# Attention loop: projections and shift row in the odd score banks, and the last layer norm of each batch inside the loop

## What was changed

The projection of k moves from `g_ps` and the shift row from `m_ps` into the second odd score bank, beside q's in the first odd one. The scores of the last block of a pair, which use both odd banks, therefore wait for the low part of k as well as that of q, and VectorE now takes the low part of k after the third maximum of the pair instead of right after that of q. The output projection moves from the end of the second half of an odd pair to the end of the first half of the following even pair. `finish` is gone: each batch is transposed, normed and stored in steps spread over halves of the following batch, with Ln and Exp in place of a square root and a reciprocal, and with the gamma product and the last sum on GpSimd. The buffer of the values holds three half-batches instead of two batches, and the loop runs for five more pair numbers.

```diff
-        v_sb = sb("v_sb", [P, 2, QT, H * HD])
+        v_sb = sb("v_sb", [P, 3, QT, N])
...
+        rest = sb("rest", [P, 2, QT, D])
+        x_in, y_tok, out_sb = sb("x_in", [P, 2, QT, D]), sb("y_tok", [P, QT, D]), sb("out_sb", [P, 2, QT, D])
+        gamma, beta = sb("gamma", [P, D]), sb("beta", [P, D])
+        stats, mv, rstd = sb("stats", [P, QT, 6]), sb("mv", [P, QT, 2]), sb("rstd", [P, QT])
 
         st_ps, m_ps = psum("st_ps", [P, 4, N]), psum("m_ps", [P, 2, N])
         o_ps, g_ps = psum("o_ps", [P, N]), psum("g_ps", [P, N])
-        spare_ps = st_ps[:, 2]
+        q_ps, k_ps, v_ps, shift_ps, yT_ps = st_ps[:, 2], st_ps[:, 3], st_ps[:, 2], st_ps[:, 3], st_ps[:, 0]
...
+        def finishing(p, after):
+
+            b = (p - after) // NPAIR - 1
+            return b if (p - after) % NPAIR == 0 and 0 <= b < B else None
...
-            return v_sb[:, i // 8 % 2, i % 4, i // 4 % 2 * N:i // 4 % 2 * N + N]
+            return v_sb[:, i // 4 % 3, i % 4]
...
                 if h == 0:
                     pe.wait_ge(q_high, p + 2)
                     pe.wait_ge(k_high, p + 2)
-                    below(pe, shift_ready, p + 1)
                 pe_maxima(pe, p + 1, s)
             if pair_ok(p):
                 if h == 0:
                     pe.wait_ge(q_low, p + 1)
                     pe.wait_ge(k_low, p + 1)
                 below(pe, exp_done, i - 1)
+                if h == 1:
+                    below(pe, y_copied, (p - 3) // NPAIR)
                 pe_scores(pe, p, s)
                 below(pe, exp_done, i)
                 if h == 0:
                     pe.wait_ge(v_ready, min(p + 8, PAIRS))
                 else:
                     pe.wait_ge(q_low, min(p + 3, PAIRS))
+                    pe.wait_ge(k_low, min(p + 3, PAIRS))
                 pe_scores(pe, p, s + 1)
             if pair_ok(p + 1):
                 pe_maxima(pe, p + 1, s + 1)
@@ -376,36 +392,39 @@
                     pe_values_in(pe, done)
             if h == 1 and p % 2 == 0 and pair_ok(p - 1):
                 pe.wait_ge(e_added, 3 * p)
-                pe.wait_ge(k_low, min(p + 3, PAIRS))
                 below(pe, y_added, (p - 2) // 2)
                 for n in range(4):
                     last = nc.tensor.matmul(g_ps[n * Q4:n * Q4 + Q4], ones[:], e_sum[:, (p - 2 + n // 2) % 4, n % 2], start=True, stop=True,
                                             tile_position=(0, n * Q4))
                 last.then_inc(r_mm, 1)
 
+            b = finishing(p, 3)
+            if h == 0 and b is not None:
+                pe.wait_ge(y_added, 4 * b + 4)
+                pe.wait_ge(exp_done, min(i + 1, 4 * PAIRS))
+                for qt in range(QT):
+                    last = nc.tensor.transpose(yT_ps[:, qt * P:qt * P + P], t.yacc[:, b * N + qt * P:b * N + qt * P + P], t.ident[:])
+                last.then_inc(yT_done, 1)
             if h == 0 and pair_ok(p + 2):
-                below(pe, exp_done, 4 * p + 2)
-                project(spare_ps, p + 2, 0).then_inc(q_mm, 1)
+                below(pe, exp_done, i + 2)
+                below(pe, q_low, p + 2)
+                project(q_ps, p + 2, 0).then_inc(q_mm, 1)
                 below(pe, k_low, p + 2)
-                if p % 2 == 0:
-                    below(pe, y_added, (p - 2) // 2)
-                else:
-                    below(pe, r_done, p - 1)
-                project(g_ps[:], p + 2, 1).then_inc(k_mm, 1)
+                project(k_ps, p + 2, 1).then_inc(k_mm, 1)
+            if h == 0 and p % 2 == 0 and pair_ok(p - 4):
+                pe.wait_ge(o_ready, p - 2)
+                for n in range(2):
+                    last = nc.tensor.matmul(g_ps[:], t.wo[:, (p - 4 + n) % NPAIR], o_sb[:, (p - 4 + n) % 4], start=n == 0, stop=n == 1)
+                last.then_inc(wo_mm, 1)
             if h == 1 and pair_ok(p + 1):
+                below(pe, exp_done, i + 2)
+                pe.wait_ge(k_low, min(p + 3, PAIRS))
                 pe.wait_ge(max_done, 4 * p + 8)
                 for qt in range(QT):
-                    last = nc.tensor.transpose(m_ps[:, 0, qt * P:qt * P + P], nmax[:, (p + 1) % 2, qt], t.ident[:])
+                    last = nc.tensor.transpose(shift_ps[:, qt * P:qt * P + P], nmax[:, (p + 1) % 2, qt], t.ident[:])
                 last.then_inc(shift_mm, 1)
             if h == 1 and pair_ok(p) and pair_ok(p + NPAIR):
-                pe.wait_ge(exp_done, i + 2)
-                values(spare_ps, p + NPAIR).then_inc(v_mm, 1)
-            if h == 1 and p % 2 == 1 and pair_ok(p - 2):
-                pe.wait_ge(o_ready, p - 1)
-                pe.wait_ge(k_low, min(p + 3, PAIRS))
-                for n in range(2):
-                    last = nc.tensor.matmul(g_ps[:], t.wo[:, (p - 3 + n) % NPAIR], o_sb[:, (p - 3 + n) % 4], start=n == 0, stop=n == 1)
-                last.then_inc(wo_mm, 1)
+                values(v_ps, p + NPAIR).then_inc(v_mm, 1)
...
+            b = finishing(p, 4)
+            if h == 1 and b is not None:
+                act.wait_ge(var_done, 4 * b + 4)
+                act.wait_ge(consts_set, 6)
+                nc.scalar.activation(rstd[:], mv[:, :, 1], ACT.Ln, bias=eps[:]).then_inc(log_done, 1)
+                act.wait_ge(log_done, b + 1)
+                nc.scalar.activation(rstd[:], rstd[:], ACT.Exp, scale=-0.5).then_inc(rstd_done, 1)
+            b = finishing(p, 3)
+            if h == 0 and b is not None:
+                act.wait_ge(yT_done, b + 1)
+                below(act, normed, b)
+                nc.scalar.activation(y_tok[:].rearrange("p c d -> p (c d)"), yT_ps, ACT.Copy).then_inc(y_copied, 1)
             if h == 0 and pair_ok(p + 2):
                 act.wait_ge(q_mm, p + 3)
                 below(act, st_done, 4 * p)
-                nc.scalar.activation(q_hi[:, (p + 2) % 3], spare_ps, ACT.Identity, bias=t.bias_all[:, 2 * j:2 * j + 1]).then_inc(q_high, 1)
+                nc.scalar.activation(q_hi[:, (p + 2) % 3], q_ps, ACT.Identity, bias=t.bias_all[:, 2 * j:2 * j + 1]).then_inc(q_high, 1)
                 act.wait_ge(k_mm, p + 3)
-                nc.scalar.activation(k_hi[:, (p + 2) % 3], g_ps[:], ACT.Identity, bias=t.bias_all[:, 2 * j + 1:2 * j + 2]).then_inc(k_high, 1)
+                nc.scalar.activation(k_hi[:, (p + 2) % 3], k_ps, ACT.Identity, bias=t.bias_all[:, 2 * j + 1:2 * j + 2]).then_inc(k_high, 1)
             if h == 1 and pair_ok(p + 1):
                 act.wait_ge(shift_mm, p + 2)
                 below(act, st_done, 4 * p)
-                nc.scalar.activation(shift[:, (p + 1) % 2], m_ps[:, 0], ACT.Copy).then_inc(shift_ready, 1)
+                nc.scalar.activation(shift[:, (p + 1) % 2], shift_ps, ACT.Copy).then_inc(shift_ready, 1)
             if h == 1 and pair_ok(p) and pair_ok(p + NPAIR):
                 act.wait_ge(v_mm, p + 9)
-                below(act, pv_done, p // NPAIR * (4 * NPAIR))
-                nc.scalar.activation(v_to(p + NPAIR), spare_ps, ACT.Copy).then_inc(v_ready, 1)
+                below(act, pv_done, p // 4 * 16)
+                nc.scalar.activation(v_to(p + NPAIR), v_ps, ACT.Copy).then_inc(v_ready, 1)
...
+        def dve_low(dve, p, low, high, psum, which, high_ready, low_ready):
+            j = p % NPAIR
+            dve.wait_ge(high_ready, p + 1)
+            nc.vector.scalar_tensor_tensor(low[:, p % 3], psum, t.bias_all[:, 2 * j + which:2 * j + which + 1], high[:, p % 3],
+                                           ALU.add, ALU.subtract).then_inc(low_ready, 1)
+
         def dve_half(dve, p, h):
-            j = (p + 2) % NPAIR
             if pair_ok(p + 1):
                 dve_maxima(dve, p + 1, 2 * h)
             if h == 0 and p % 2 == 1 and pair_ok(p - 2):
                 dve_reciprocal(dve, (p - 3) // 2, 1)
+            if h == 1 and pair_ok(p + 2):
+                dve_low(dve, p + 2, k_lo, k_hi, k_ps, 1, k_high, k_low)
+            if h == 1 and p % 2 == 0 and pair_ok(p - 4):
+                g, b = (p - 4) // 2, (p - 4) // NPAIR
+                dve.wait_ge(wo_mm, g + 1)
+                below(dve, y_added, g)
+                acc = t.yacc[:, b * N:b * N + N]
+                if g % 4 == 0:
+                    nc.vector.scalar_tensor_tensor(acc, g_ps[:], t.out_bias[:, 2:3], acc, ALU.add, ALU.add).then_inc(y_added, 1)
+                else:
+                    nc.vector.tensor_tensor(acc, g_ps[:], acc, ALU.add).then_inc(y_added, 1)
             if pair_ok(p + 1):
                 dve_maxima(dve, p + 1, 2 * h + 1)
             if h == 1 and p % 2 == 0 and pair_ok(p - 1):
                 dve_reciprocal(dve, (p - 2) // 2, 0)
             if h == 0 and pair_ok(p + 2):
-                dve.wait_ge(q_high, p + 3)
-                nc.vector.scalar_tensor_tensor(q_lo[:, (p + 2) % 3], spare_ps, t.bias_all[:, 2 * j:2 * j + 1], q_hi[:, (p + 2) % 3],
-                                               ALU.add, ALU.subtract).then_inc(q_low, 1)
-                dve.wait_ge(k_high, p + 3)
```

(180 more changed lines are left out.)

## What the kernel has to compute

```python
x = L0_attn_x                                    # (8, 512, 128) f32
xn = layernorm(x)
# attention, H=16 heads of HD=64
Q, K, V = xn @ Wq.T + bq, xn @ Wk.T + bk, xn @ Wv.T + bv
w = softmax(einsum('bnhd,bmhd->bhnm', Q, K) * scale)
y = xn + (einsum('bhnm,bmhd->bnhd', w, V) @ Wo.T + bo)
attn = layernorm(y) * gamma + beta
out = x + attn + experts(xn)                     # top 2 of 8 experts per token
```

## Where the time went without the edit

| | |
|---|---|
| time, median of 3 runs | 1341.55 us (1339.65 to 1346.11) |
| the profiled execution: time, span | 1343.14 us, 1341.4 us |
| busy share PE / DVE / ACT / POOL | 83% / 54% / 47% / 54% |
| stretch 460 to 1300 us (840 us): PE, DVE, ACT, POOL busy | 780.29, 472.61, 405.61, 559.06 us; PE clock 0.99 |
| stretch 1318 to 1342 us: PE, DVE busy | 0.00, 19.41 us |
| output projection, four matmul passes | 1.98 us at 712.07 us |
| in `finish`: yb copy, 4 pieces of 128x1024 | 4.27 us |
| in `finish`: statistics, aggregation, 8 tiles each | 1.68 us, 0.64 us |
| in `finish`: 8 tile operations with POOL idle | 2.19 us at 1330.75 us |
| GpSimd addition, 128x1024 | 2.35 us |

### Profiler output for the unedited kernel

One profiled execution on the slowest core, in us unless ns is written; L12 is line 12 of the kernel. 1 busy time (PEld: TensorE's weight loads), 2 busy tenths in 40 slices (PEclk: granted clock), 3 DMA queues, 4 the chain that ended last, 5 costly groups with the idle time before them and its releaser, 6 DMA issues. The chain is left out here.

```text
span 1341.4 us, 19580 instructions
## 1 busy us (share of the span) xinstructions
PE 1115.9 (83%) x6316; PEld 668.7 (50%) x6317; DVE 728.8 (54%) x1070; ACT 626.0 (47%) x1057; POOL 730.2 (54%) x525
## 2 busy tenths in 40 slices
PE   4142399999879999999999999999999999999840
PEld 3032388888645554455455454554545544544320
DVE  7663144444355555655565556665566655556338
ACT  2072255555445545545455455554454544544322
POOL 2277211111136676677666776666766666676733
PEclk9555699999989999999999999999999999999965
DMA  5063111111000001100001000010000100001132
GB/s 204 8 196 110 38 47 47 51 47 47 26 2 20 23 20 26 33 21 22 21 22 36 21 22 21 22 34 22 22 21 23 32 25 20 22 21 30 28 82 63
DMA packets 62199, 53.60 MB, mean 40 GB/s; under 512 B 11360, under 2 KB 49568, under 8 KB 62128
## 3 DMA queue, kind: packets, MB, share of 16 engines
q1 hardware_dynamic: 48240, 39.55, 10.7%
q0 software_dynamic: 4096, 8.40, 2.1%
q10 hardware_dynamic: 9792, 4.72, 1.1%
HBM read 20.13 MB, written 15.73 MB: 27 GB/s over the span
## 5 line engine op out<-in xcount | busy, mean ns | idle before, releaser
L445 DVE TENSOR_REDUCE nmax<-m_ps 128x2 f32<-128x1024 f32 x256 | 310.9, 1215 | 78.7 <-PE m_ps L335 78.7
L484 POOL TENSOR_TENSOR e_sum<-e_sum,e_sb 128x1024 f32<-128x1024 f32 x128 | 303.1, 2368 | 62.5 <-ACT e_sb L415 53.1
L415 ACT ACTIVATE e_sb<-st_ps 128x1024 f32<-128x1024 f32 x256 | 248.7, 1023 | 173.4 <-PE st_ps L329 173.4
L346 PE MATMUL o_ps<-e_sb,v_sb 128*64 128x512 f32 x1024 | 248.6, 606 | 0.0
L484 POOL TENSOR_TENSOR e_sum<-e_sb 128x1024 f32<-128x1024 f32 x64 | 153.1, 2392 | 103.3 <-ACT e_sb L415 102.6
L498 POOL TENSOR_TENSOR o_sb<-o_sb,r_rows 128x512 f32<-128x512 f32 x64 | 80.2, 1273 | 142.6 <-DMA r_rows<-r_inv 142.6
L335 PE MATMUL m_ps<-k_hi,q_hi 64*128 64x512 f32 x512 | 122.6, 470 | 39.3 <-DVE nmax L445 29.2
L451 DVE RECIPROCAL r_inv<-g_ps 128x256 f32<-128x256 f32 x64 | 111.9, 1750 | 54.4 <-PE g_ps L382 54.4
L435 ACT ACTIVATE shift<-m_ps 128x512 fp32r<-128x512 f32 x64 | 38.2, 598 | 182.6 <-PE m_ps L398 182.6
L1172 POOL CAST exp_pick<-block_rows 128x128 fp32r (+1 forms) x72 | 21.0, 293 | 180.1 <-PE exp_y_ps L1114 173.1
L346 PEld LDWEIGHTS o_ps<-e_sb,v_sb 128*64 128x64 f32 x1024 | 62.3, 136 | 112.8 <-issue 72.6
(11 more groups left out here) (213 smaller groups left out, 1922.0 us busy)
## 6 DMA issues: line engine op xcount, KB each, us to landing
r_rows<-r_inv SPq DMA_DIRECT2D x256, 64.0 KB, 2.0
x_rows<-nrm_zeros SPq DMA_DIRECT2D x8, 576.0 KB, 7.6
exp_x_blk<-x_rows SPq DMA_DIRECT2D x36, 128.0 KB, 2.1
y_rows<-exp_y_blk ACTq DMA_DIRECT2D x36, 128.0 KB, 1.8
wex_w_in<-in_w_v SPq DMA_DIRECT2D x16, 256.0 KB, 3.1
xn_rows<-in_x SPq DMA_DIRECT2D x4, 512.0 KB, 5.3
fin_x_in<-in_x SPq DMA_DIRECT2D x4, 512.0 KB, 7.0
out<-fin_out_sb SPq DMA_DIRECT2D x4, 512.0 KB, 3.2
```

Of the source, the lines that this page charges most:

```text
L346: last = nc.tensor.matmul(o_ps[rows], v_sb[:, p // NPAIR % 2, kc, c0:c0 + HD], e_sb[:, i % 4, head], start=kc == 0, stop=kc == 3)
L415: nc.scalar.activation(e_sb[:, i % 4], st_ps[:, s % 2 * 2:s % 2 * 2 + 2], ACT.Exp).then_inc(exp_done, 1)
L445: nc.vector.tensor_reduce(nmax[:, p % 2, qt, 0:P:HD], m_ps[:], axis=AX.X, op=ALU.max, negate=True).then_inc(max_done, 1)
L484: nc.gpsimd.tensor_tensor(e_sum[:, p % 4], first, e_sb[:, i % 4], ALU.add).then_inc(e_added, 1)
```

## A guess before measuring

TensorE was taken to set the attention loop's pace, busy 780 of 840 us, with a serial VectorE tail behind it. Sum: 1341.5 - 34 + 32 + 10, about 1350 us, range 1318 to 1372.

## Measured

The edit cost 0.73% of the run time.

| | before | after |
|---|---|---|
| time, median of 6 runs | 1342.25 us | 1352.43 us |
| ratio to before, 95% interval | | 1.0073 [1.0055, 1.0091] |
| the profiled execution: time, span | 1343.14, 1341.4 us | 1351.51, 1349.8 us |
| start of the first copy of `o_ps` in the loop | 395.98 us | 394.60 us |
| end of the last sum into yacc | 1294.97 us | 1335.45 us |

The change costs 0.7%. That is the remainder of two large terms: from the first copy to the last sum the loop takes 940.9 us instead of 899.0, 42 more, and what follows the last sum takes 32 us less. (The loop also starts 1.4 us earlier; together that makes the 8.4 us between the two spans.)

A forecast was written before the change was run, and what follows sets the result against it.

The forecast's parts named there:

- a shorter tail: Behind the last sum into yacc: about 12 us left of 46, as only one batch remains; gain 34 us.
- a longer pair: Attention loop: later last scores, less the waits removed, net +0.5 us per pair over 62 pairs, +32 us.
- the layer norm's steps in the loop: Seven batches bring transposes, statistics and norms into the loop, about 1.3 us each; +10 us in all with possible VectorE slowing.
- two short activations: In the tail after the last sum: two short activations, put at 0.6 us of the about 12 left.
- the store: End of the tail: a store and semaphores, put at 4 us of the about 12 left.
- The wait per pair: Last scores wait for k_lo behind the third maximum, 1.6 us, in even pairs 1.3; +0.85 per pair without the old 0.6.
- the old wait for the maximum: TensorE's wait of about 0.6 us for the third maximum before the change; claimed to fall away.
- the old waits falling away: Per pair: 0.6 us for the third maximum, 0.2 for GpSimd at the output projection, about 0.1 for the shift.
- The slowing beside GpSimd: VectorE's tile operations took 12.64 instead of 2.19 us while GpSimd streamed; part may come back, within the +10 us.
- 1310 us: Faster case: TensorE's stall before the last scores only replaces existing waits, so the tail's 34 us remain; chance of faster 0.30.

## Afterwards

### Why the prediction was right, and what it had wrong

The prediction said 1350 us (range 1318 to 1372), as the sum of a shorter tail (-34), a longer pair (+32) and the layer norm's steps in the loop (+10). Measured were 1352.43 us, 1.0073 [1.0055, 1.0091] times the kernel before, with -32 for the tail and +42 for the loop.

**The main cause.** The loop became 42 us longer because the last scores of each pair wait for the low part of k (`k_lo` in the trace). Its projection now lies in a score bank, so the scores cannot overwrite that bank until VectorE has read it, and VectorE reads it only after a maximum of 1.22 us. In every pair TensorE stands still for 1.1 to 1.4 us there, and its last scores start 1.28 to 1.56 us later than before. With the low part of k alone put back ahead of that maximum, and the banks, the later output projection and the layer norm in the loop left as the change has them, the kernel took 1270.3 us: 82 us less than the change, and 0.9476 [0.9453, 0.9500] of the kernel before. So the rest of the change is worth 72 us: 32 in the tail and 40 in a shorter loop. It is the new bank and the late reading together that cost, as the length of two pairs shows:

| us for two pairs | low part of k ahead of the maximum | behind it |
|---|---|---|
| k's projection apart from the scores (kernel before, its order of the output projection) | 27.96 | 27.27 |
| k's projection in the score bank (the rest of the change too) | 26.63 | 29.02 |

Late reading gains 0.7 us where the bank is private and costs 2.4 us where it is shared. No run moves the bank alone, so the difference between the rows of the table also holds the rest of the change.

**The tail: right, a little too large.** The estimate was 12 us behind the last sum, a gain of 34; it took 14.4, a gain of 32. The terms of the estimate add up to 11.3, so 3.1 us are missing in them. Of these 1.3 us are a load of ScalarE's tables between the logarithm and the exponential, which the sum had left out as "two short activations"; a second load of the same length runs beside the statistics and costs nothing. Another 1.5 us are the store, 5.5 us from its issue to the end of the span where 4 were put; the rest is spread over the other steps. The Trainium skill's "ScalarE: Activation LUTs" (Table sets: the hidden batching unit) counts one load for a logarithm and an exponential after it, because one set has both; this trace shows two in every batch, 16 in all, and the measurement decides.

**The wait per pair: right for the right reason.** From the old timeline it was worked out that `k_lo` behind the maximum delays the last scores by 1.6 us in odd pairs and 1.3 in even ones. They start 2.82 and 2.56 us after the maxima matmul of their half, where it was 1.26 and 1.28 before: 1.56 and 1.28 us later. (The trace prints idle times of 1.37 and 1.14, as it counts them from the modelled end of the matmul before. The same holds of the old wait for the maximum, put at 0.6 us in the prediction and printed as 0.40: the matmul that waits for it starts 0.82 us after the one ahead of it, and 0.23 us after it where nothing is waited for.) With the old waits falling away the sum was 1.0 us for two pairs; measured 29.02 - 27.96 = 1.06. Over the whole loop that is 30 us, where 32 were put. In even pairs the trace puts the wait down to an exponential which ended 0.06 us after `k_lo`. With `k_lo` early, these scores started before that exponential did, so it had not been the cause.

**The layer norm's steps: 10 us expected, some 18 measured.** The plain work was as forecast: the transposes lengthen a pair by 0.4 us and the tile operations another by 1.0, 1.4 us per batch. The slowing beside GpSimd, 12.64 us for eight tile operations in the old tail, did not come back: the four take 1.11 us, as GpSimd stands still then, waiting 4 us for rows that a DMA brings. That the steps fall into this pause was luck for the prediction, which had not looked where they fall: with the same four operations half a pair later, beside GpSimd's sums, the kernel took 1373.2 us, 21 more. What the forecast lacked was the clock. The tile operations stretch the wait for `k_lo` to 2.4 us, and behind it the granted clock is at the lower level for a while, in five of seven batches: in one of them eight passes with the values take 3.60 us instead of 1.94, and the pair 16.0 us instead of 14.3. So 7 x 1.4 + 5 x 1.65 = 18 us. The kernel before in turn had a pair that took 0.7 to 1.2 us longer in four batches and shorter delays in others, some 5 us in all, which are not in the new one. Seven batches hold 28 times two pairs: 28 x 1.06 + 18 - 5 = 43 us, and the loop gained 42; the last batch, which computes no more values, takes 1 us less than before apart from its norm. So it is luck in part that the loop's total came out as forecast, 32 + 10 = 42: the norm's steps cost 8 us more, and 2 us less in the wait, the 5 and the 1 took them back.

**What stood on the other side.** The prediction named 1310 us, if the new wait only replaced old ones. It did replace them, but with nearly twice as much: in the view of the waits the old ones come to 23.1 us for the maximum, 24.3 - 12.4 us for GpSimd (the 12.4 lie in the tail) and 7.6 us for the shift row, some 0.8 us for each of 56 pairs, and the new ones to 45.8 + 31.9 us, some 1.4 us.

### What to carry to other kernels

When a buffer moves into one that a busier engine needs next, what counts is no longer when its contents are used but when its last reader lets it go: the read that frees a shared bank goes ahead of work that nobody waits for yet. An order that pays with a private buffer can be the loss with a shared one, so the two are judged together. And where the trace names a releaser, look at what else ended within a tenth of a microsecond, and at what the program really waits for.

### What the runs showed of the hardware that was not expected

- After TensorE had stood still for 2.41 us amid dense work, the granted clock was at the lower of its two levels, 1.2 of 2.4 GHz, for a while (0.73 to 0.76 on average over the next 6.3 us) in five of seven batches, and the pair lost some 1.65 us more than the wait; in the other two it stayed at 1.00 after the same wait. In the stretches of 56 us in which TensorE waited only 1.1 to 1.4 us at a time it was 1.00.
- VectorE's tile operations (one operand from a buffer, two scalars per partition) took 342 ns with GpSimd idle, and 1246 ns in the median and up to 2443 ns when moved beside GpSimd's sums of 2.4 us; the kernel became 21 us slower by this move of half a pair. The Trainium skill's "SBUF — State Buffer" (Who interferes with whom) says that an operation of this kind can enter a mode that uses the ports shared with GpSimd, and that the engine that issues first then holds them for a whole instruction. The 4.97 us of three operations beside 4.93 us of two sums agree.
